# Low-rank conditioned layer: rank products of two rounds in one stage, one held load, last stores as blocks

### Which function is being tuned?

```python
z1 = einsum('bfi,bir->bfr', x, s) / 256
z  = einsum('bfr,bor->bfo', z1, s) / 16
y  = einsum('bfi,oi->bfo', x, W) + fc_bias + z + b      # W is 256 x 256, b is one row per sample
out = x + gelu(y)
```

### Which lines change?

The rank products of rounds 2 and 3, of 4 and 5, and of 6 and 7 each run as one stage, ahead of `finish` of rounds 1, 3 and 5; before, rounds 2 and 7 had a stage of their own, and 3 and 4, 5 and 6 shared one. SP does not issue the load of group 8 until `y_done` has reached 4, which `finish(0)` brings about. The stores of the last two groups, which leave unit by unit, go to contiguous blocks of DRAM, and the host puts the blocks in order.

```diff
                 if g == EARLY + 1:
                     load_piece(2, "u")
                     load_piece(3, "u")
+                if g == AHEAD:
+                    sp.wait_ge(y_done, 4)
                 load_piece(g, "all")
                 if g >= AHEAD:
                     store(g - AHEAD)
...
                 wait_added(sp, u)
-                sp.dma_start(out[unit // C, :, at + lo:at + hi], x_unit(unit, lo, hi)).then_inc(part_stored, 16)
+                sp.dma_start(block_of(out[unit // C], at + lo, hi - lo), x_unit(unit, lo, hi)).then_inc(part_stored, 16)
...
             for k in range(2, K):
-                if k in (3, 5):
+                if k % 2 == 0:
                     ranks(k, k + 1)
-                elif k in (2, K - 1):
-                    ranks(k)
                 finish(k - 1).then_inc(y_done, 4)
                 main(2 * k)
```

More of the change, by code:

```diff
@@ L556 @@
     r = run_bass_kernel_spmd(nc, [arrays], core_ids=[0])
-    outT = np.asarray(r.results[0]["outT"])
+    outT = np.array(r.results[0]["outT"])
+    parts = [(at, BANK) for at in range(0, X_LEN, BANK)]
+    for g in range(WHOLE, G):
+        if g == LAST:
+            parts = [(0, BANK), (BANK, BANK // 2), (BANK + BANK // 2, BANK // 2)]
+        flat = outT[g].ravel()
+        outT[g] = np.concatenate([flat[P * at:P * (at + n)].reshape(P, n) for at, n in parts], 1)
     return np.ascontiguousarray(outT.reshape(G, P, C, BANK).transpose(0, 3, 2, 1)).reshape(x.shape)
```

### What does the profiler show before the change?

The page is one execution under the profiler, slowest core; times in us unless marked ns, Lnnn a source line. Parts: engine busy times, 40 slices in busy tenths (PEclk is TensorE's granted clock), DMA queues, the critical chain, the costliest instruction groups (busy, mean ns, idle before and its releaser), DMA issues.

```text
span 70.6 us, 1761 instructions
## 1 busy us (share of the span) xinstructions
PE 66.3 (94%) x717; PEld 51.0 (72%) x717; DVE 47.8 (68%) x70; ACT 50.2 (71%) x86; POOL 11.9 (17%) x26
## 2 busy tenths in 40 slices
PE   5989999999999999999999999999999999999910
PEld 2256877687688887878878888878788868768900
DVE  1239754969999949743997397273987497474850
ACT  3569189269699399469978996089978993694620
POOL 3000401440594400120004000300013001300000
PEclk9999999999999999999999999999999999999999
DMA  0999999999999999999999999835252606026794
GB/s 0 259 403 363 328 376 418 400 403 420 414 410 420 419 366 356 417 412 440 384 404 403 385 367 340 345 120 209 95 209 88 265 28 274 37 102 283 304 339 160
DMA packets 7191, 21.47 MB, mean 304 GB/s; under 512 B 784, under 2 KB 2192, under 8 KB 7184
## 3 DMA queue, kind: packets, MB, share of 16 engines
q1 hardware_dynamic: 7040, 21.11, 77.8%
q10 hardware_dynamic: 144, 0.26, 1.0%
HBM read 12.98 MB, written 8.39 MB: 303 GB/s over the span
## 4 chain that ended last, share of the span: by engine, by line
PE 90%; DMA 5%; DVE 1%; ACT 1%; issue 0%
PE py L395 63%; PE py L480 13%; PE pz L463 11%; DMA raw<-first 5%; PE py L409 3%; DVE raw L343 1%; ACT py L277 1%
## 5 line engine op out<-in xcount | busy, mean ns | idle before, releaser
L395 PE MATMUL py<-x_hi,w_hi 128*128 128x512 f32 (+1 forms) x64 | 26.1, 408 | 0.0
L395 PE MATMUL py<-x_lo,w_hi 128*128 128x512 f32 (+1 forms) x64 | 24.7, 386 | 0.0
L395 PE MATMUL py<-x_hi,w_lo 128*128 128x512 f32 (+1 forms) x64 | 24.5, 383 | 0.0
L343 DVE TENSOR_TENSOR raw<-py,raw 128x512 f32<-128x512 f32 (+1 forms) x31 | 19.6, 667 | 6.8 <-ACT py L277 6.7
L277 ACT ACTIVATE py<-py 128x512 f32<-128x512 f32 (+1 forms) x31 | 16.4, 559 | 8.2 <-PE py L480 6.9
L324 DVE TENSOR_TENSOR x_lo<-raw,x_hi 128x1024 fp32r<-128x1024 f32 x12 | 16.5, 1378 | 5.5 <-ACT x_hi L259 5.5
L269 ACT COPY py<-bias 128x512 f32<-128x512 f32 (+1 forms) x29 | 15.6, 570 | 2.6 <-DVE raw L343 2.6
L395 PEld LDWEIGHTS py<-x_hi,w_hi 128*128 128x128 f32 x64 | 12.0, 188 | 3.8 <-ACT w_hi L250 0.2
L395 PEld LDWEIGHTS py<-x_hi,w_lo 128*128 128x128 f32 x64 | 12.0, 188 | 2.7 <-issue 0.2
L259 ACT CAST x_hi<-raw 128x1024 fp32r<-128x1024 f32 x12 | 12.5, 1042 | 1.7 <-DMA raw<-packed 1.7
L395 PEld LDWEIGHTS py<-x_lo,w_hi 128*128 128x128 f32 x64 | 12.0, 188 | 2.1
(11 more groups left out here) (20 smaller groups left out, 10.8 us busy)
## 6 DMA issues: line engine op xcount, KB each, us to landing
raw<-packed SPq DMA_DIRECT2D x12, 768.0 KB, 7.6
outT<-raw SPq DMA_DIRECT2D x14, 512.0 KB, 5.3
raw<-packed SPq DMA_DIRECT2D x6, 256.0 KB, 4.8
raw<-packed SPq DMA_DIRECT2D x6, 128.0 KB, 5.3
outT<-raw SPq DMA_DIRECT2D x3, 256.0 KB, 2.1
raw<-first SPq DMA_DIRECT2D x2, 256.0 KB, 3.5
raw<-first ACTq DMA_DIRECT2D x1, 256.0 KB, 3.5
raw<-first SPq DMA_DIRECT2D x2, 128.0 KB, 4.6
```

What stands on the lines that cost most here:

```text
L343: nc.vector.tensor_tensor(x, y_of(u), x, ALU.add).then_inc(added, 1)
L395: return nc.tensor.matmul(y_of(u), w[:, c, o * P:(o + 1) * P], x[g % XR][:, c * BANK + lo:c * BANK + hi], start=u < LATE_BIAS and (n, c) = ...
```

### How fast was the old version?

| what | value |
|---|---|
| time, median of two runs | 72.65 us |
| time of the profiled execution | 72.31 us |
| its span in the profile | 70.6 us |
| TensorE matmuls busy | 66.3 us, 94% of the span |
| ScalarE, VectorE, GpSimd busy | 50.2, 47.8, 11.9 us |
| granted TensorE clock | full in every slice |
| DMA from 8 to 30 us | mean 400 GB/s |
| TensorE's waits that the profile names | 0.8 us at the start, 0.2 us for the first load |

### What did the forecast say?

TensorE was taken to set the time, waits there reaching the end almost one for one: 0.8 us wait left, less 0.14 for the saved stage and 0.1 for block stores, 0.56 us more, 73.2 us; range 72.1 to 74.3.

### Faster or slower?

Slower: a run takes 2.8% more time than it did.

The kernel became slower: 74.85 us (median of 11 runs, 74.23 to 76.73) against 72.69 us (10 runs of the kernel before, 72.17 to 73.49), a ratio of 1.028 with the 95% interval 1.023 to 1.033. The prediction was 73.2 us with 74.3 as the upper bound and 0.15 for slower by over 2%.

The account below looks back on a forecast made before the run.

Parts of the forecast that it names:

- a wait of 1.8 us for group 7: TensorE, ready at 19.5 us for the first joint stage, would wait until 21.3 us if nothing else changed.
- the hold of group 8's load: Issuing group 8 at 15.0 instead of 10.9 us clears group 7's way, gives back 1 us, leaves 0.8 us wait.
- the stage that is saved: On TensorE, two rank stages of 1.01 us each become one joint stage of 1.88 us: 0.14 us less.
- block stores: In the tail after the last addition, storing the last store as a block saves 0.1 us.
- half of a 2 us load: A 768 KB load takes 2 us at 400 GB/s; the hold was expected to give back half, 1 us.
- a landing at 21.3 us: Group 7's load, issued near 10.4 us and taking about 10.9 us, would land near 21.3 us.
- The way to the other side: The hold gives back all 2 us, no TensorE wait remains, and two small savings leave 72.4 us; no separate chance given.

Follow-up runs that it names:

- the change run again: The same kernel as the change, nothing altered, profiled once more at full clock: 74.32 us, span 72.6 us.

### Why was the prediction wrong?

The forecast was a wait of 1.8 us for group 7, of which the hold of group 8's load gives back 1 us, less 0.14 us for the stage that is saved and 0.1 us for block stores: 0.56 us slower. The measured loss is 2.16 us (74.85 against 72.69).

The main cause, a wait for group 7, was foreseen; that nothing would take 1 us off it was not. The joint rank stage of rounds 2 and 3 asks for group 7, which lands at 21.4 us, while the stage of round 2 alone began at 19.47 us: in a profile of the change at full clock it begins at 21.61 us, 2.14 us later, and the span is 2.0 us longer. With the rest of the change kept and this stage reading only groups that had landed before it, the kernel took 72.92 us (ratio 1.001, 0.995 to 1.006): that wait is the whole loss. With the stage asking for groups up to 6 alone it took 73.03 us.

The step that failed is the hold. The prediction let group 8's packets compete with group 7's and put half of a 2 us load down as gain; no row showed that they compete, or that it would be half. Measured, no gain shows: group 7 took 10.9 us from issue to landing in the kernel before and 11.5 us with the joint stages alone, both without a hold, 10.9 to 11.7 us in five profiles with the hold, and 11.2 us when group 8 was held until group 7 had landed, so that no later load was behind it; that last kernel took 74.87 us beside 74.58 us for the change on the same chip. In the trace of before, group 8's shares landed 1.85 to 1.89 us behind group 7's on the sixteen DMA engines, about the time that one load of 768 KB takes at 400 GB/s (2 us), as they would standing in line behind group 7. The Trainium skill's page "DMA: Bandwidth & Descriptors", section "Queues, rings and completion order", has it that each engine consumes descriptors in ring order; the 1.85 us agree. Had the hold been put at zero, the same sum, 72.65 + 1.8 - 0.14, less 0.1 for the stores, would have given 74.2 us.

The wait itself was sized well: 1.8 us from a landing at 21.3 us, against a landing at 21.36 us and a start 0.25 us after it, which makes 2.14 us. Those 0.25 us from landing to the first matmul were left out. That the forecast landing met this profile's within 0.1 us is in part luck: in the eight profiles group 7 landed between 21.34 and 22.51 us.

The saved stage held: from the joint stage to the last addition the work takes 48.24 us after and 48.37 us before, 0.13 us less. The 0.1 us for block stores did not come: the last store is waited for 1.5 us before and after, and with the hold and the blocks alone the kernel took 73.14 us (ratio 1.002, 0.995 to 1.009). With the measured terms the sum is 72.69 + 2.14 - 0.13 = 74.7 us.

The way to the other side that the prediction gave, a hold that gives back all 2 us and 72.4 us, is excluded by the same runs.

### What carries over to other kernels?

Where two stages are joined, the joint one asks for its inputs at the earlier one's time: look up when the last of them lands, and set that against what a stage saves (0.13 us here, against a start 2.1 us later). Before counting on a hold, look whether the transfers overlap at all: here group 8's shares landed a whole load behind group 7's, holding it brought group 7 no sooner, and held until group 7 had landed it left the DMA engines nearly idle for 2.3 us (34 GB/s). A load's landing is that of its slowest share, here 0.7 to 1.6 us after the other fifteen, so leave it more room than bytes over bandwidth say.

### What did the runs show of the hardware?

A load waits for its last share. In the kernel before and in the kernels run here, group 7's last share landed 0.7 to 1.6 us after the last but one. In each of these traces a single 16 KB packet on the queue labelled "instruction" runs for 1.0 to 1.1 us between 16.4 and 19.4 us. Before the change it starts at 16.38 us, and group 6 is already late by one share (18.84, then 19.55 us); with the change run again it starts at 18.11 us, and group 6 is whole (18.50, then 18.60 us) while group 7 is late (20.44, then 21.36 us). So the lag begins with the load that is in flight when that packet runs, and group 8 behind it has nearly the same (0.71 and 0.88 us). In all eight traces one packet of the loads starts 0.01 to 0.02 us before the 16 KB packet ends and takes 0.65 us, while no other packet of a load or a store that starts between 15 and 21 us takes more than 0.37; this looks like the engine on which the 16 KB packet ran. The Trainium skill's page "Runtime: NRT & Kernel Launch", section "Instruction fetch mechanics", says that instructions are refilled in 16 KiB blocks over DMA queues of the sequencers; the packet's size agrees. That the packet causes the lag is argued from these times; no run took it away. If the stage could have begun 0.25 us after the fifteenth share, the change run again would have started it at 20.44 + 0.25 = 20.69 us instead of 21.61: by this estimate 0.9 us of the wait is the one late share.

Behind a long wait TensorE's granted clock fell in some executions. With group 8 held until group 7 had landed, TensorE waited 2.30 us; the granted clock is then 0.55 from 21.72 to 25.14 us, most of that stretch at 1.2 GHz in place of 2.4, and the joint stage takes 3.42 us. In the first profiled execution of the change, after 2.12 us of wait, the joint stage took 2.70 us and the stage behind it 1.95 us in place of 1.10. In the change run again, after 1.26 us of wait, the clock stayed at 1.00 and the joint stage took 1.96 us; with the joint stages alone it stayed at 1.00 after 1.69 us. So in the kernel with the longest hold the fallen clock cost 3.42 - 1.96 = 1.5 us on top of the wait.

The wait also takes up differences in the start. TensorE came to the joint stage at 19.42 us when group 8 was held until group 7 had landed and at 20.35 us in the change run again, yet began it at 21.72 and 21.61 us.
